# Reordering one iteration of a pipelined attention phase: row moves spread among the loads, and a division placed ahead of the second pair of maxima

## The chip, the core and the metric

One of the eight cores of a Trainium2 chip runs the whole program. The metric is the device time of one execution in microseconds; lower is better.

## What is computed

The input `x` is 32 sequences of 256 tokens of width 256, float32. The program is a small two-block network:

```
h  = cond_ffn(x)                      # one of 8 gated MLPs (hidden 512), picked per sequence
h  = h + attention(rmsnorm(h))        # 16 query heads, 4 key/value heads, head size 16, causal
h  = h + moe(rmsnorm(h))              # 8 experts 256x256, the best two per token, softmax of their logits
x1 = x + h
y  = lora(x1)                         # base projection and 8 low-rank ones mixed per sequence
x2 = x1 + experts(y) + shared(y)      # 16 experts, each takes its 32 best tokens per sequence; one shared MLP
```

Only the attention step matters here. For each sequence and head it is `softmax(mask(q k^T) / 4) v`, and then the output projection.

## The kernel before

The program has four stages one after the other: the conditional MLP, attention together with the routing and first part of the MoE, the low-rank and shared MLP, and the experts. The change is in the second, `attention_phase`, which takes roughly the stretch from 300 to 970 us.

**Its loop.** Each engine runs its own `body(i)`, written out for i = -2 to 31, and they meet at semaphores. One iteration works on several sequences at once, in a software pipeline. The norm, keys, values and queries are made for sequence i + 3, the scores and their maxima for i + 1, the exponentials and weighted values for i, the heads are turned and divided for i - 1 and the output projection, residual and routing logits done for i - 2. Every second iteration (i even, from 4 on) also does "picks": the choice of the two best experts for a pair of sequences. The scatters of rows to the MoE's sorted order, on the POOL queue, run in every iteration from i = 5.

**The scores, twice.** Maxima are taken from scores with the query on the partition (`scores(i, r)`, r = 0, 1, 2, lines L1771 and L1778), in six pieces of 128x1024: `maxima(s, r, h)`, L1292, reads two banks of the `ring` in PSUM. r = 0 and 1 belong to the second 128 tokens (q = 1), r = 2 to the first (q = 0). `split_max(s, q)` (L1297, L1299) parts the 16 maxima into a high and a low half; TensorE turns them (`turn_max(i, q)`, L1833, into `piece_b`); they are kept as `shift` (L1303 on VectorE, L1199 on ScalarE), and SP's DMAs (`move_shift`, L979) put them into spare rows of the query tile. `turned_scores(i, r)` (L1797, L1802) then has the key on the partition and the maximum already subtracted, so that ScalarE's exponential (L1179) gives the weights.

**Two shared banks.** `piece_a` and `piece_b` are one PSUM bank each. Who may write next is fixed by an order of use and counted by the semaphores `a_free` and `b_free`:

```
A_ORDER = (("out_proj", -2, B), ("values_q1", -1, B), ("heads_q0", -1, B), ("heads_q1", -1, B), ("q", 3, B), ("values_q0", 0, B))
B_ORDER = (("shift_q0", 0, B), ("norm_t", 3, B), ("h_t", -2, B), ("kv", 3, B), ("shift_q1", 1, B), ("route", -2, B + 1), ("out_t", -1, B))
```

So the queries ("q", products of `nt_hi`/`nt_lo` with `wqk`, lines L60 to L62 into `piece_a`) may begin when `divide(i, 1)` has read the turned heads of "heads_q1". And `turn_max(i, 1)` ("shift_q1") may write `piece_b` when `keep_kv` has read the keys and values of "kv". `keep_kv` on VectorE is two reductions into `v` (L696), then L698, then L700, which frees the bank. It stands behind `split_max(s, 1)` on its engine.

**The division.** `inverse_sums(i, q)` (L1310) takes the reciprocals of the softmax sums out of `piece_a`, `divide(i, q)` (L1315) multiplies the heads by them into `o`. `divide` waits for the semaphore of `inverse_sums`.

**TensorE's order** in the second half of an iteration: `heads(i, 1)`, `keys_values`, `turned_scores(i, 2)`, `queries` 0 and 1, `turn_max(i, 1)`, `scores(i, 2)`, with picks `prefix`, then `gate`, `turn_out` (L1844; it waits for `keep_logits`, L1392), `values(i, 0)`.

**SP's queue.** It issues, in order: `move_shift(i, 0)`; the load of `c0r` (L969, 256 KB, for `residual` of the next iteration) and of `x` (L974, 256 KB); the store of `sums` (L984, 256 KB); the load of `c0n` (L628, 256 KB) for sequence i + 5; eight moves of rows within the query tile of sequence i + 2 (`move_beside_low`, L735 and L736, 32 KB each), which wait first for ScalarE's `copy_low` (L719); `move_shift(i + 1, 1)`; and four `move_high` (L727).

Of the kernel before, what the change touches and what calls it, by code (L numbers as in the profile page):

```python
# [15 lines left out]
B, S, D = 32, 256, 256  # L16
# [48 lines left out]
NH, NKV, HD = 16, 4, 16  # L65
G = NH // NKV
VW = NKV * HD
HALF = 2 * HD
# [508 lines left out]
class Front:  # L577
# [148 lines left out]
            even, odd = slice(32 * g, 32 * g + HD), slice(32 * g + HD, 32 * g + HALF)  # L726
            sp.dma_start(q_t[even, 0, 1:G:2, :], q_t[odd, 0, 0:G:2, :]).then_inc(self.heads_in[b % 2], 16)  # L727

    def move_beside_low(self, sp, b, q_t):

        sp.wait_ge(self.q_lo_done, b + 1)
        q_t = q_t.bitcast(F32)
        for g in range(NKV):
            even, odd = slice(32 * g, 32 * g + HD), slice(32 * g + HD, 32 * g + HALF)
            sp.dma_start(q_t[even, 1, 1:G:2, :], q_t[odd, 0, 0:G:2, :]).then_inc(self.heads_in[b % 2], 16)  # L735
            sp.dma_start(q_t[odd, 1, 0:G:2, :], q_t[even, 0, 0:G:2, :]).then_inc(self.heads_in[b % 2], 16)  # L736


def beside(nc, out, width, rows, toks, weights, start):
# [13 lines left out]
def attention_phase(nc, sem, c0, at, front, x, sums, sorted_rows, results, routes, shared, we_source, later_weights, shared_sources, ended):  # L753

    with ExitStack() as ctx:
# [15 lines left out]
        q_t = [front.q_t[:], sb("q_t1", [P, 2, G, S], F32R)[:], *(t[:].rearrange("p (h j s) -> p h j s", h=2, j=G) for t in (shared.gu_lo, shared.gu_hi))]  # L771
# [125 lines left out]
        def later(i, n):  # L897
            return i[0], i[1] + n

        def exists(b):  # L900
            return not isinstance(b[0], int) or 0 <= 4 * b[0] + b[1] < B

        def times(a, b, c):

            return (4 * a) * b[0] + (a * b[1] + c)
# [55 lines left out]

        @block.sync
        def _(sp):
            def load_to_add(b):

                if exists(later(b, -2)):
                    sp.wait_ge(a_free, per_a("out_proj", b) + 1)
                    alone(sp)
                sp.dma_start(c0r[b[1] % 2][:], c0[bass.ds(times(1, b, 0), 1)].rearrange("b p t d -> (b p) t d")).then_inc(c0r_in[b[1] % 2], 16)  # L969
                n = b[1] % 4  # L970

                until(sp, sum_out[n], 16 * turn4(b))
                alone(sp)
                sp.dma_start(x_sb[n][:], x[bass.ds(times(1, b, 0), 1)].rearrange("b p t d -> (b p) t d")).then_inc(x_in[n], 16)  # L974

            def move_shift(b, q):
                sp.wait_ge(b_free, per_b(f"shift_q{q}", later(b, -q)) + 1)
                for h in range(2):
                    sp.dma_start(q_t[b[1] % 4].bitcast(F32)[HD + h:P:32, 0, :, q * P:(q + 1) * P], shift[q][h * NH:(h + 1) * NH, :].bitcast(F32)).then_inc(shift_in[q], 16)  # L979

            def store(b):
                sp.wait_ge(sum_done, times(1, b, 1))
                alone(sp)
                sp.dma_start(sums[bass.ds(times(1, b, 0), 1)].rearrange("b p t d -> (b p) t d"), x_sb[b[1] % 4][:]).then_inc(sum_out[b[1] % 4], 16)  # L984

            def clear_spare_tile(e):
                if e == 0:
                    sp.wait_ge(zeros_set, 1)
                at_ = EM * REGION + e * P
                sp.dma_start(sorted_rows[at_:at_ + P, :], zeros[:]).then_inc(zeros_out, 16)  # L990

            def load_later(n):
                if n < WE_PARTS:
                    sp.dma_start(part_of(routes.we, n), part_of(we_source, n)).then_inc(routes.we_in, 16)
                else:
                    dst, src, arrived = later_weights[n - WE_PARTS]
                    sp.dma_start(dst[:], src).then_inc(arrived, 16)

            def load_rows(s):
                if s == 0:  # L1000
                    sp.wait_ge(turned_done[NKV - 1], 3 * (B - 1))
                    sp.wait_ge(list_a_step, LIST_A)
                    for p in range(2):
                        sp.wait_ge(scattered[p], 64 * ((COUNTED + 1) // 2))
                if s == EARLY_STEPS:
                    sp.wait_ge(list_b_step, LIST_B)
                    sp.wait_ge(zeros_out, 16 * EM)
                    sp.wait_ge(cleared, 16 * EM)
                    for p in range(2):
                        sp.wait_ge(scattered[p], 64 * (B // 2))  # L1010
                word = nc.values_load(routes.tile_rows[0:1, s:s + 1], engines=(SP,), min_val=0, max_val=(1 << 20) - 1,
                                      skip_runtime_bounds_check_because="the word packs two tile numbers of ten bits")
                until(sp, so_turned_done, s - 7)
                for c in range(2):
                    at_ = nc.s_assert_within(P * ((word >> (10 * c)) & 1023), 0, SORTED - P, skip_runtime_bounds_check_because="the list holds tiles of sorted_rows alone")
                    sp.dma_start(rows_sb[s % 8][:, c, :], sorted_rows[bass.ds(at_, P), :]).then_inc(rows_in[s % 8], 16)

            def body(i):
                if i[1] == START:
                    for p in range(2):  # L1020
                        sp.wait_ge(front.c0_out[p], 16 * (PAIRS - p))
                    sp.wait_ge(front.c0_last, 16)
                    front.load(sp, 2)
                if exists(i):
                    move_shift(i, 0)
                if exists(later(i, -1)):
                    load_to_add(later(i, -1))
                if exists(later(i, -3)):
                    store(later(i, -3))
                if exists(later(i, 5)):  # L1030
                    front.load(sp, i[1] + 5)
                if exists(later(i, 2)):
                    front.move_beside_low(sp, i[1] + 2, q_t[(i[1] + 2) % 4])
                if exists(later(i, 1)):
                    move_shift(later(i, 1), 1)
                if exists(later(i, 3)):
                    front.move_high(sp, i[1] + 3, q_t[(i[1] + 3) % 4])
                if 0 <= i[1] - 4 < EM:
                    clear_spare_tile(i[1] - 4)
                if 0 <= i[1] - 12 < WE_PARTS + len(later_weights):  # L1040
                    load_later(i[1] - 12)

            over_batches(body)
            load_to_add((0, B - 1))
            for s in range(STEPS):
                load_rows(s)
                if s == 7:
                    store((0, B - 3))
                elif s == 4:
                    sp.wait_ge(values_done[1], NKV * (B - 1))  # L1050
                    sp.dma_start(shared.raw_places[0], shared_sources[0]).then_inc(shared.raw_in, 16)
                elif s == 10:
                    sp.wait_ge(values_done[1], NKV * B)
                    for place, source in zip(shared.raw_places[1:], shared_sources[1:]):
                        sp.dma_start(place, source).then_inc(shared.raw_in, 16)
                elif s == 12:
                    store((0, B - 2))
                elif s == 24:
                    store((0, B - 1))
            for s in range(LAST_STORES, STEPS):  # L1060
                sp.wait_ge(so_kept_done, s + 1)
                sp.dma_start(results[2 * P * s:2 * P * (s + 1), :].rearrange("(c p) d -> p c d", p=P), done_sb[s % 4]).then_inc(stored_last, 16)
            for n in range(4):
                sp.wait_ge(sum_out[n], 16 * B // 4)
                sp.wait_ge(stored[n], 16 * ((LAST_STORES - n + 3) // 4))
            sp.wait_ge(stored_last, 16 * (STEPS - LAST_STORES))
# [217 lines left out]
        def _(dve):  # L1284
            def maxima(b, r, h):
                dve.wait_ge(scores_done, times(12, b, 4 * r + 2 * h + 2))
                banks, groups = slot_pair(2 * r + 1, h)[:], slice(2 * h, 2 * h + 2)
                if r < 2:
                    out, src = neg_max[1][:, groups, 2 * r:2 * r + 2], banks.rearrange("p g (j s) -> p g j s", j=2)
                else:  # L1290
                    out, src = neg_max[0][:, groups, :], banks.rearrange("p g (j s) -> p g j s", j=G)
                nc.vector.tensor_reduce(out, src, AX_X, ALU.max, negate=True).then_inc(max_done, 2)  # L1292
# [275 lines left out]
            def body(i):  # L1568
# [48 lines left out]
                    inverse_sums(i, 1)  # L1617
                if picks:
                    mark_both(m_pick)
                if has_scores:  # L1620
                    maxima(s, 1, 1)
                if has_before:
                    divide(i, 1)
                if has_scores:
                    split_max(s, 1)
                if has_next:
                    front.keep_kv(dve, i[1] + 3, k_t[(i[1] + 3) % 4], v[(i[1] + 3) % 4])
# [1701 lines left out]
```

## Time and profile before

| | |
|---|---|
| median of 3 runs | 2151.74 us (2144.64 to 2154.61) |
| the profiled execution | 2150.04 us, its span 2148.4 us |
| busy, share of the span | PE 94%, weight loads 82%, DVE 65%, ACT 53%, POOL 45% |
| mean granted TensorE clock | 0.96 |
| DMA | 298.65 MB, mean 139 GB/s |

The names: PE is TensorE (PEld its weight loads), DVE is VectorE, ACT ScalarE, POOL GpSimd, SP the queue that issues most of the DMAs. Times inside the trace are microseconds from the start of the span. The end of a matmul is modelled. A bracket at the end of a row is idle time of the engine ahead of it, and what ended it. Where one tile's name stands for several buffers, as `sh_gu_lo`, `t_more_hi`, `k_t` or `sh_dn_hi` for the query and key tiles, the buffer changes from iteration to iteration and the work doesn't.

### The profile page before, as it was taken

What the parts mean: (1) busy time and instruction counts of PE and PEld (TensorE: products, weight loads), DVE (VectorE), ACT (ScalarE), POOL (GpSimd) and SP (SyncE); (2) the same over time, 40 slices, a digit from 0 to 9 for tenths busy, and PEclk for the clock granted to TensorE, in tenths of its full rate; (3) what the DMA queues carried; (4) which work ended last, traced back from release to release, by engine and by line L of the source; (5) the groups of instructions that cost most, each with busy time, mean ns of one, the idle gap of its engine ahead of it and who ended that gap; (6) DMA issues with size and microseconds to landing.
All of it is one profiled execution on the core that took longest, in us unless ns stands there. A gap on an engine that the chain in (4) does not pass through costs nothing. (4 is left out here: it accounts for less than half of the span.)

```text
span 2148.4 us, 51643 instructions
## 1 busy us (share of the span) xinstructions
PE 2013.1 (94%) x17928; PEld 1769.0 (82%) x17928; DVE 1390.4 (65%) x2818; ACT 1149.2 (53%) x2123; POOL 962.5 (45%) x1062
## 2 busy tenths in 40 slices
PE   7999978999999899989987999999999999999997
PEld 7999976666666666658987999999978888888886
DVE  7888855777777777765645777788745454545452
ACT  7777745666666666646552333344345454545452
POOL 0000002355555555645734444444255656565653
PEclk9999987899899999979998999999999999999999
DMA  8776622233333333317974444454245454545442
GB/s 296 268 264 256 251 62 57 65 111 105 100 119 101 120 101 107 99 62 258 313 248 143 148 150 137 152 178 146 79 118 118 90 117 90 117 89 117 90 88 30
DMA packets 148258, 298.65 MB, mean 139 GB/s; under 512 B 27377, under 2 KB 78322, under 8 KB 141810
## 3 DMA queue, kind: packets, MB, share of 16 engines
q1 hardware_dynamic: 98034, 186.18, 26.3%
q0 software_dynamic: 50048, 110.14, 20.1%
q8 instruction: 108, 1.77, 0.4%
q14 instruction: 68, 0.56, 0.1%
HBM read 187.17 MB, written 95.42 MB: 132 GB/s over the span
## 5 line engine op out<-in xcount | busy, mean ns | idle before, releaser
L1081 POOL TENSOR_SCALAR_AFFINE_SELECT weights_diag<-weights_diag 128x512 f32<-128x512 f32 x256 | 156.1, 636 | 251.1 <-ACT weights_diag L1179 250.9
L1292 DVE TENSOR_REDUCE neg_max<-ring 128x4 f32<-128x1024 f32 (+1 forms) x192 | 232.6, 1214 | 38.6 <-PE ring L1778 37.8
L3096 DVE TENSOR_TENSOR ex_hid<-ex_up_ps,gelu 128x512 f32<-128x512 f32 x128 | 86.9, 688 | 173.5 <-ACT gelu L3006 164.5
L3006 ACT ACTIVATE gelu<-ex_gate_ps 128x512 f32<-128x512 f32 x128 | 76.3, 596 | 189.0 <-PE ex_up_ps L62 188.0
L2429 POOL DMA_INDIRECT picked_rows<-results,lo_row_now x128 | 133.8, 1045 | 56.1 <-issue 29.7
L2958 POOL DMA_INDIRECT out<-c0n,row_put x64 | 101.0, 1578 | 117.2 <-ACT c0n L3022 107.1
L1089 POOL DMA_INDIRECT sorted_rows<-h_sb,row_now x128 | 126.9, 991 | 53.3 <-issue 32.2
L60 PE MATMUL ex_down_ps<-ex_dn_lo,ex_hid_hi 128*128 128x256 f32 x512 | 144.4, 282 | 2.8 <-issue 2.8
L61 PE MATMUL ex_down_ps<-ex_dn_hi,ex_hid_lo 128*128 128x256 f32 x512 | 144.4, 282 | 0.0
L62 PE MATMUL ex_down_ps<-ex_dn_hi,ex_hid_hi 128*128 128x256 f32 x512 | 144.2, 282 | 0.0
L1179 ACT ACTIVATE weights_diag<-ring 128x1024 f32<-128x1024 f32 x128 | 130.7, 1024 | 21.6 <-PE ring L1802 19.0
L360 POOL DMA_DIRECT2D c<-c_sb x31 | 17.2, 553 | 273.3 <-DVE c_sb L430 273.3
L3089 DVE TENSOR_TENSOR ex_xt_lo<-ex_turned,ex_xt_hi 128x512 fp32r<-128x512 f32 x64 | 41.2, 685 | 107.0 <-ACT ex_xt_hi L3000 91.3
L3013 ACT ACTIVATE ex_hid_hi<-ex_hid 128x512 fp32r<-128x512 f32 x128 | 79.1, 628 | 41.3 <-DVE ex_hid L3096 37.9
L60 PEld LDWEIGHTS ex_down_ps<-ex_dn_lo,ex_hid_hi 128*128 128x128 f32 x512 | 96.2, 188 | 4.6 <-issue 3.3
L2476 ACT ACTIVATE ht_hi<-turned 128x512 fp32r<-128x512 f32 x32 | 19.2, 599 | 149.9 <-PE turned L2763 149.9
L61 PEld LDWEIGHTS ex_down_ps<-ex_dn_hi,ex_hid_lo 128*128 128x128 f32 x512 | 96.3, 188 | 1.4
L62 PEld LDWEIGHTS ex_down_ps<-ex_dn_hi,ex_hid_hi 128*128 128x128 f32 x512 | 96.7, 189 | 0.0
L3101 DVE TENSOR_TENSOR ex_hid_lo<-ex_hid,ex_hid_hi 128x512 fp32r<-128x512 f32 x128 | 86.8, 688 | 7.4 <-ACT ex_hid_hi L3013 2.2
L2440 POOL DMA_DIRECT2D out<-out_sb x31 | 23.4, 756 | 138.5 <-DVE out_sb L2618 131.8
L60 PE MATMUL ps_up<-x_lo,ug_hi 128*128 128x256 f32 x256 | 73.4, 287 | 11.7 <-DVE ug_lo L438 11.0
L1824 PE MATMUL piece_a<-weights_diag,v 128*32 128x512 f32 x512 | 82.1, 719 | 1.7 <-DVE h_sb L1339 1.2
(457 smaller groups left out, 7876.7 us busy)
## 6 DMA issues: line engine op xcount, KB each, us to landing
ug_raw<-in_w_ug SPq DMA_DIRECT2D x32, 1028.0 KB, 4.9
dn_raw<-in_w_dn SPq DMA_DIRECT2D x32, 640.0 KB
q_t<-sorted_rows SPq DMA_DIRECT2D x136, 128.0 KB
moe_w<-in_expert_gu SPq DMA_DIRECT2D x16, 1024.0 KB
results<-c0n POOLq DMA_DIRECT2D x33, 256.0 KB
x_raw<-in_x_t SPq DMA_DIRECT2D x32, 256.0 KB, 5.2
c0n<-c SPq DMA_DIRECT2D x32, 256.0 KB
c0r<-c SPq DMA_DIRECT2D x32, 256.0 KB
```

Source lines behind the costliest of these rows:

```text
L60: nc.tensor.matmul(out, lhs_hi, rhs_lo, start=start, stop=False)
L61: nc.tensor.matmul(out, lhs_lo, rhs_hi, start=False, stop=False)
L62: return nc.tensor.matmul(out, lhs_hi, rhs_hi, start=False, stop=stop)
L1081: nc.gpsimd.affine_select(part, part, [[0, G], [1, P]], ALU.is_ge, 0.0, base=0, channel_multiplier=-1).then_inc(kept_done, 1)
L1089: nc.gpsimd.indirect_dma_start(out=sorted_rows, out_offset=to, in_=h_sb[b[1] % 4][:, t, :], in_offset=None).then_inc(scattered[b[1] % 2], 16)
L1179: nc.scalar.activation(tile[:, 2 * h:2 * h + 2, :], slot_pair(2 * r, h)[:], ACT.Exp).then_inc(exp_done, 2)
L1292: nc.vector.tensor_reduce(out, src, AX_X, ALU.max, negate=True).then_inc(max_done, 2)
L1824: last = nc.tensor.matmul(piece_a[32 * g:32 * g + 32, :], v[b[1] % 4][:, k, g, :], tile[:, g, :], start=(c == 0), stop=(c == len(parts) - 1))
L2429: nc.gpsimd.indirect_dma_start(out=picked[par][:, n, :], out_offset=None, in_=results, in_offset=bass.IndirectOffsetOnAxis(ap=row_now[par] ...
L2958: nc.gpsimd.indirect_dma_start(out=out_rows, out_offset=bass.IndirectOffsetOnAxis(ap=at, axis=0), in_=eo[c][n], in_offset=None, compute_op ...
L3096: nc.vector.tensor_tensor(hid[f % 2][:], up_ps[f % 2][:], gelu[f % 2][:], ALU.mult).then_inc(hid_done, 1)
L3101: nc.vector.tensor_tensor(hid_lo[c][:, f, :], hid[f % 2][:], hid_hi[c][:, f, :].bitcast(F32), ALU.subtract).then_inc(hid_lo_done, 1)
```

## The change

It has two parts.

On SP, the eight moves of `move_beside_low` are split into four calls of two. They are issued between the other transfers: two moves, `c0r`, two moves, `x`, two moves, the store, two moves, `c0n`. The wait for `copy_low` is in the first call and so stands ahead of the `c0r` load now. `load_to_add` becomes `load_first` (`c0r`) and `load_second` (`x`).

On VectorE, `divide(i, 1)` goes ahead of `maxima(s, 1, 1)`. The order was: reciprocal, `mark_both` (with picks), maxima, divide, `split_max`. It is: reciprocal, `mark_both`, divide, maxima, `split_max`.

```
-    def move_beside_low(self, sp, b, q_t):
-
-        sp.wait_ge(self.q_lo_done, b + 1)
+    def move_beside_low(self, sp, b, q_t, g):
+
+        if g == 0:
+            sp.wait_ge(self.q_lo_done, b + 1)
         q_t = q_t.bitcast(F32)
-        for g in range(NKV):
-            even, odd = slice(32 * g, 32 * g + HD), slice(32 * g + HD, 32 * g + HALF)
-            sp.dma_start(q_t[even, 1, 1:G:2, :], q_t[odd, 0, 0:G:2, :]).then_inc(self.heads_in[b % 2], 16)
-            sp.dma_start(q_t[odd, 1, 0:G:2, :], q_t[even, 0, 0:G:2, :]).then_inc(self.heads_in[b % 2], 16)
+        even, odd = slice(32 * g, 32 * g + HD), slice(32 * g + HD, 32 * g + HALF)
+        sp.dma_start(q_t[even, 1, 1:G:2, :], q_t[odd, 0, 0:G:2, :]).then_inc(self.heads_in[b % 2], 16)
+        sp.dma_start(q_t[odd, 1, 0:G:2, :], q_t[even, 0, 0:G:2, :]).then_inc(self.heads_in[b % 2], 16)
...
                 if exists(i):
                     move_shift(i, 0)
+                def move_beside_low(g):
+                    if exists(later(i, 2)):
+                        front.move_beside_low(sp, i[1] + 2, q_t[(i[1] + 2) % 4], g)
+
+                move_beside_low(0)
                 if exists(later(i, -1)):
-                    load_to_add(later(i, -1))
+                    load_first(later(i, -1))
+                move_beside_low(1)
+                if exists(later(i, -1)):
+                    load_second(later(i, -1))
+                move_beside_low(2)
                 if exists(later(i, -3)):
                     store(later(i, -3))
+                move_beside_low(3)
                 if exists(later(i, 5)):
                     front.load(sp, i[1] + 5)
-                if exists(later(i, 2)):
-                    front.move_beside_low(sp, i[1] + 2, q_t[(i[1] + 2) % 4])
                 if exists(later(i, 1)):
                     move_shift(later(i, 1), 1)
...
                 if picks:
                     mark_both(m_pick)
-                if has_scores:
-                    maxima(s, 1, 1)
                 if has_before:
                     divide(i, 1)
                 if has_scores:
+                    maxima(s, 1, 1)
                     split_max(s, 1)
```

## Rows read from the trace of the kernel before

**Rows 1.** Busy time by engine over the steady stretch; then clock, DMA share, GB/s.

```profile
430.00:930.00 500.00, 457.00 (x5985) 331.64 (x5982) 365.67 (x960) 324.99 (x640) 275.57 (x355) 0.96 0.35 106
```

**Rows 2.** TensorE's waits, 430 to 930 us: total us, times, longest.

```profile
PE piece_b L1844 <- DVE logits L1392: 12.4, 24, 0.9
PE piece_a L60 <- DVE o L1315: 11.4, 18, 0.8
```

**Rows 3.** Timeline of VectorE, an iteration with picks: start, length, line, operation.

```profile
709.64 0.25 DVE L1310 RECIPROCAL rinv<-piece_a 128x16 f32<-128x16 f32 x1
709.80 0.47 DVE L1368 TENSOR_TENSOR chosen<-one_hot 128x32 bf16<-128x32 f32 x1
710.20 1.21 DVE L1292 TENSOR_REDUCE neg_max<-ring 128x4 f32<-128x1024 f32 x1
711.33 0.41 DVE L1315 TENSOR_TENSOR o<-piece_a,rinv 128x256 f32<-128x256 f32 x1
711.66 0.16 DVE L1297 TENSOR_TENSOR max_parts<-neg_max,nothing 128x16 fp32r<-128x16 f32 x1
...
712.86 0.48 DVE L700 SCALAR_TENSOR_TENSOR t_more_hi<-t_more_hi,k_rows,piece_b 128x256 fp32r<-128x256 f32 x1
...
715.41 1.23 DVE L1292 TENSOR_REDUCE neg_max<-ring 128x8 f32<-128x1024 f32 x1 [0.18 <-PE ring L1778]
```

**Rows 4.** Timeline of TensorE, the same iteration.

```profile
710.77 0.41 PE L1802 MATMUL ring<-sh_gu_lo,sh_dn_hi 32*128 32x256 f32 x8
711.79 0.39 PE L60 MATMUL piece_a<-nt_lo,wqk_hi 128*128 128x256 f32 x1 [0.62 <-DVE o L1315]
...
713.19 0.28 PE L62 MATMUL piece_a<-nt_hi,wqk_hi 128*128 128x256 f32 x1
713.39 0.28 PE L1833 MATMUL piece_b<-at_ident,max_parts 128*32 128x128 f32 x1
```

**Rows 5.** Timeline of VectorE, the next iteration, without picks.

```profile
729.89 0.25 DVE L1310 RECIPROCAL rinv<-piece_a 128x16 f32<-128x16 f32 x1
730.06 1.16 DVE L1292 TENSOR_REDUCE neg_max<-ring 128x4 f32<-128x1024 f32 x1
731.14 0.41 DVE L1315 TENSOR_TENSOR o<-piece_a,rinv 128x256 f32<-128x256 f32 x1
731.46 0.17 DVE L1297 TENSOR_TENSOR max_parts<-neg_max,nothing 128x16 fp32r<-128x16 f32 x1
```

**Rows 6.** Timeline, another iteration without picks, the end of its scores and the maxima.

```profile
692.95 0.72 PE L1778 MATMUL ring<-maskb,at_placeb 32*128 32x512 bf16 x16
...
693.97 1.21 DVE L1292 TENSOR_REDUCE neg_max<-ring 128x8 f32<-128x1024 f32 x1
```

**Rows 7.** Timelines of TensorE and VectorE in an early iteration (i = 3).

```profile
401.17 0.27 PE L62 MATMUL piece_a<-nt_hi,wqk_hi 128*128 128x256 f32 x1
401.88 0.28 PE L1833 MATMUL piece_b<-at_ident,max_parts 128*32 128x128 f32 x1 [0.43 <-DVE sh_dn_hi L700]
...
401.34 0.48 DVE L700 SCALAR_TENSOR_TENSOR sh_dn_hi<-sh_dn_hi,k_rows,piece_b 128x256 fp32r<-128x256 f32 x1
```

**Rows 8.** Timeline of SP's issues, and of ScalarE's `copy_low`, one iteration.

```profile
700.99 0.38 SPq L969 DMA_DIRECT2D c0r<-c  x1
...
702.84 0.65 SPq L735 DMA_DIRECT2D q_t<-q_t  x1
...
707.40 0.59 SPq L736 DMA_DIRECT2D q_t<-q_t  x1
714.05 1.20 SPq L979 DMA_DIRECT2D sh_gu_hi<-shift  x2
...
700.19 0.62 ACT L719 ACTIVATE q_t<-q_t 128x512 fp32r<-128x512 f32 x1
```

**Rows 9.** Busy time of two iterations without picks, cut at L1303; columns as rows 1.

```profile
678.90:699.40 20.50, 19.10 (x240) 13.32 (x239) 14.15 (x34) 12.82 (x27) 10.79 (x14) 0.92 0.38 118
...
719.80:739.20 19.40, 17.74 (x240) 12.86 (x239) 14.18 (x35) 13.04 (x27) 10.77 (x14) 1.00 0.37 113
```

More of the change, by code:

```diff
@@ L963, in _, with load_first @@
         def _(sp):
-            def load_to_add(b):
+            def load_first(b):
                 if exists(later(b, -2)):
@@ L969, in load_to_add, with load_second @@
                 sp.dma_start(c0r[b[1] % 2][:], c0[bass.ds(times(1, b, 0), 1)].rearrange("b p t d -> (b p) t d")).then_inc(c0r_in[b[1] % 2], 16)
+            def load_second(b):
                 n = b[1] % 4
@@ L1043, in _ @@
             over_batches(body)
-            load_to_add((0, B - 1))
+            load_first((0, B - 1))
+            load_second((0, B - 1))
             for s in range(STEPS):
```

## The prediction

> **What bounds the kernel now.** I take the profiled execution at its own time: a span of 2148.4 us in a run of 2150.0, against a median of 2151.7 (the table above); what I add is small, so it is added to the median. The change lies wholly in the attention phase, so the second view is the busy time of its steady part: TensorE is busy 457 of 500 us, VectorE 366, ScalarE 325, at a mean clock of 0.96 [rows 1]. No engine is full; TensorE's order sets the pace and the question is what it waits for. The third view is TensorE's waits: two kinds matter here: for `keep_logits` before `turn_out` (12.4 us in 24 waits) and for `divide` before the queries (11.4 us in 18) [rows 2]. The last one is what the edit on VectorE touches. The two other engines' order around it I read from the timelines of two neighbouring iterations, one with picks (even) and one without (odd).
>
> In the even one `maxima(s, 1, 1)` takes 710.20 to 711.41 and `divide` 711.33 to 711.74 [rows 3]; TensorE has finished `turned_scores(2)` at 711.18 and stands 0.62 us until `divide` is done, then makes the twelve query products, the last of them starting at 713.19, then `turn_max(i, 1)` at 713.39 [rows 4]. But `turn_max` writes `piece_b` and must also wait for the end of `keep_kv`, whose last operation, L700, runs 712.86 to 713.34 [rows 3]: 0.05 us before it starts. So the queries and `keep_kv` arrive together. The early iteration [rows 7] shows which wait holds when they don't: there the last query starts at 401.17, `turn_max` could follow some 0.2 us later as in [rows 4], yet it starts at 401.88, 0.43 us of idle put down to L700, which ran 401.34 to 401.82. From `turn_max` on the order is tight: `scores(2)`, the maxima that wait for it (0.18 us of idle, [rows 3]), the logits after the maxima, and the 0.5 us wait of `turn_out` for them [rows 2].
>
> **Part one: the divide ahead of the second maxima.** It adds nothing; it moves 0.41 us of work ahead of 1.21 us.
> What it gives: in the even iteration `divide` can follow L1368, so it starts at 710.20 instead of 711.33. Done at 710.61, it is ahead of `turned_scores(2)`, and the queries start 0.6 us earlier. In the odd iteration the same: it now starts at 731.14 [rows 5]. That is 0.6 us of TensorE's idle gone at that place.
> What is late next: `turn_max(i, 1)`. Its queries are now ready at about 712.8, but `keep_kv` stands behind `split_max`, and that behind both moved operations. The sum of their work is the same, so L700 doesn't end earlier. The 0.6 us stand again ahead of `turn_max`, and its `shift`, ScalarE's `keep_q`, `low_q` and `scores(2)` all hang on it. Gain passed on: 0.
> What it costs: today the maxima are followed by an operation that doesn't need them, and the operations overlap at their seams. L1310 ends at 730.14, the maxima behind it start at 730.06; they end at 731.22, `divide` starts at 731.14; it ends at 731.55, L1297 starts at 731.46 [rows 5]. In the new order `divide` needs the reciprocal just ahead of it, and `split_max` the maxima just ahead of it. A wait on the instruction just before leaves no overlap, about 0.04 us of gap instead. Odd iteration, counted from the start R of L1310 at 729.89: now L1297 starts at R+1.57. New: reciprocal to R+0.25, `divide` R+0.29 to R+0.70, maxima from R+0.62 at their undisturbed 1.22 (1.21 in [rows 3], 1.16 here), to R+1.84, L1297 at R+1.88. Later by 0.31 us. Even iteration: L1368 stands between reciprocal and divide, so only the second seam opens. Now L1297 starts 1.46 us after the maxima's start [rows 3]; new: divide 0 to 0.41, maxima 0.33 to 1.55, L1297 at 1.59. Later by 0.13 us. The 0.04 is an estimate (after [rows 3]: L700 ends 713.34, TensorE starts on it at 713.39); with 0 and with 0.1 us the two figures are 0.09 and 0.23, or 0.19 and 0.43.
> Passed on: L700 and `turn_max` move by as much, `scores(2)` with them, and so the maxima that wait for it. In some odd iterations those maxima don't wait for the scores: at 693.97 they start 0.3 us after the scores' end at 693.67 [rows 6], behind `low_q`, so of the 0.31 about half is left.
> Sum: the pair stands in 30 iterations, in 28 of them with `keep_kv` behind it. 13 even ones with picks: 13 x 0.13 = 1.7. 15 without: 10 x 0.31 = 3.1, and 5 like [rows 6], by my count over the timelines, x 0.15 = 0.8. The last two, where `turn_max` waits for `split_max` itself, 0.4. Together +6 us. Bounds: 3 us (seam gap 0) to 9 us (0.1). Below nothing is excluded only if `turn_max` doesn't wait for L700, which is a rival.
>
> The Trainium skill, "VectorE: DVE Perf Modes", section "The DRAIN you can't avoid", says that a next operation waits for the pipe to empty whatever it depends on, and that the semaphore between chained operations costs nothing extra. By that the seams would cost the same in either order and the sum were 0. Rows 6 disagree: three seams in a row begin 0.08 to 0.09 us before the end of the operation ahead.
>
> **Part two: the moves between the loads.** The same twelve DMAs are issued by the same queue, SP's; only their order changes. The eight moves of an iteration take 0.59 to 0.65 us each, 702.84 to 707.99, behind four transfers issued from 700.99 on [rows 8]. New: two moves, `c0r`, two, `x`, two, store, two, `c0n`. The four large ones are issued 1.3, 2.6, 3.9 and 5.2 us later, the first moves 1.9 us earlier. Who waits for them: `c0r` is read by `residual` one iteration on, and `c0n` by `square_sums` one on, 19 to 20 us later [rows 9]; `x` and the store later still. The moves are read by `scores` of the next iteration, over 10 us after the last issue. The wait on `q_lo_done` now stands ahead of the loads: `copy_low` (L719) ends at 700.81, before SP is done with the shift moves that stand ahead [rows 8], so it costs nothing. What stands behind in the queue is `move_shift(i+1, 1)`: SP is idle from 707.99 to 714.05 ahead of it [rows 8], and 6.1 us cover any of this. Without that cover every late move would delay `turned_scores(0)`. None of TensorE's large waits is for a DMA [rows 2]. POOL's queue isn't passed. I take 0; bounds: one issue of 0.6 us saved or lost in each of 28 iterations if a queue that I can't see from here matters, 17 us either way, which I hold unlikely.
>
> **Rivals.**
> 1. *The gain passes.* If `turn_max` follows the queries and not `keep_kv`, the 0.6 us are gained: 28 x (0.6 - 0.05) = 15 us, 2136. For it: in [rows 4] the start 0.2 us behind the last query would also fit. Against it: [rows 7], with 0.43 us of wait for L700. Chance 0.08.
> 2. *The seams cost nothing.* 2152. For it: the sum of work is unchanged. Against it: [rows 5]. Chance 0.17.
> 3. *The clock.* An iteration without picks takes 20.5 us at a granted clock of 0.92 (part of it at the lower level, 1.2 GHz) and 19.4 at 1.00 [rows 9]: a fall costs 1.1 us. Of the 24 iterations in [rows 1] nine hold one. TensorE's idle of 0.6 us moves from ahead of the queries to behind them, nearer to the idle ahead of `turn_out`. If ten or so more iterations then fall, 2157 + 11 = 2168: chance 0.15; this one decides for slower. If about eight fewer do, 2157 - 9 = 2148: 0.10. The Trainium skill, "TensorE: Matmul & The Clock Gate", Part 1, states that the array runs at half clock after it was idle; the rows show both levels, but not what triggers a fall here.
> 4. *The spread moves free something.* With the loads no longer in one burst, POOL's scatters or the shift moves land sooner: 0.3 us an iteration, 9 us, 2143 at best with the seams' cost hidden. Nothing in the waits speaks for it. Chance 0.05.
>
> **The numbers.** Forecast: 2157 us, chance 0.45, its own range 2153 to 2161. With the rivals: 2144 to 2168 leaves out the first rival, part of the fourth and the far part of the third. A measurement of this kernel tells about 0.5% (11 us) from no change: the three runs lie 10 us apart. Faster by more, under 2141: rival 1 and a little of 4, 0.10. Slower by more, over 2162.5: rival 3 and the forecast's tail, 0.20. Within: 0.70.
>
> **What the profile after should show.** TensorE's wait for `divide` ahead of the queries gone or under 2 us in all; in its place a wait of L1833 for L700 of 0.5 to 0.9 us in nearly every iteration, 15 us or more in all. L1297 starts 0.04 us after the maxima's end, and in odd iterations `divide` 0.04 after L1310's. The stretch from L1310 to the end of L700 longer by 0.1 (even) and 0.3 us (odd). The wait of `turn_out` for the logits unchanged. On SP the eight moves in pairs between four transfers, and idle time of 5 us or more ahead of L979. The forecast is wrong if L1833 starts earlier relative to `turned_scores(2)` than now, if the number of iterations with a clock under 1.00 changes by more than four, or if a wait on a DMA appears on an engine.

## The result, and the profile after

The changed kernel takes 2172.18 us, median of 24 runs (2157.43 to 2342.24), against 2152.4 of the kernel before in as many (2143.46 to 2169.75). The ratio is 1.0087, 95% interval 1.0070 to 1.0104: slower by 0.9%, some 19 us. One of the 24 runs, 2342 us at a mean clock of 0.786, and three runs of other kernels (3363, 3807 and 4856 us) were far slower than the rest, and the ratios and the table below are without them; the next slowest of the changed kernel is 2183.25. The forecast of 2157 and its range, which ended at 2168, are missed.

Its profiled execution took 2174.8 us, with a span of 2173.2 and a mean clock of 0.950 (before 2148.4 and 0.96). The steady stretch first, as [rows 1]: us, busy time of PE, PEld, DVE, ACT and POOL, granted clock, DMA share, GB/s.

```profile
430.00:930.00 500.00, 458.99 (x5695) 328.03 (x5693) 353.83 (x916) 309.65 (x614) 263.31 (x340) 0.91 0.34 102
```

In the same 500 us TensorE issues 5695 instructions where it issued 5985, 5% fewer, and yet is as busy: 459 us against 457. The clock says why: 0.91 against 0.96. In the trace's record of the clock the lower level (1.2 GHz) begins 19 times in this stretch, 92 us in all; before it was 10 times and 37 us. That is one of the signs of being wrong that the prediction named.

TensorE's waits in the stretch, as [rows 2]: total us, times, longest.

```profile
PE piece_b L1843 <- ACT weights_full L1190: 11.9, 15, 1.1
PE piece_b L1854 <- DVE logits L1403: 10.5, 23, 0.9
...
PE piece_b L1843 <- DVE sh_dn_lo L700: 1.6, 2, 0.9
PE piece_b L1843 <- DVE k_t L700: 1.5, 2, 1.0
PE piece_b L1843 <- DVE sh_dn_hi L700: 1.1, 1, 1.1
PE piece_b L1843 <- DVE t_more_hi L700: 0.9, 1, 0.9
```

The queries' wait for `divide` is gone. In its place `turn_max` (L1843 here, L1833 before) waits in 21 of these iterations, 17 us. Most of it is put down to ScalarE's exponential L1190, but `turn_max` doesn't wait for an exponential; that one only ends at nearly the same time. The timelines name the right one: `turn_max` starts 0.06 us after the end of L700 in 22 of the 23 iterations 5 to 27. VectorE in an iteration with picks, as [rows 3]:

```profile
803.52 0.24 DVE L1321 RECIPROCAL rinv<-piece_a 128x16 f32<-128x16 f32 x1
803.69 0.48 DVE L1379 TENSOR_TENSOR chosen<-one_hot 128x32 bf16<-128x32 f32 x1
804.09 0.41 DVE L1326 TENSOR_TENSOR o<-piece_a,rinv 128x256 f32<-128x256 f32 x1
804.42 1.21 DVE L1303 TENSOR_REDUCE neg_max<-ring 128x4 f32<-128x1024 f32 x1
805.66 0.18 DVE L1308 TENSOR_TENSOR max_parts<-neg_max,nothing 128x16 fp32r<-128x16 f32 x1
...
806.87 0.48 DVE L700 SCALAR_TENSOR_TENSOR t_more_hi<-t_more_hi,k_rows,piece_b 128x256 fp32r<-128x256 f32 x1
```

TensorE in the same iteration, as [rows 4]; a bracket is idle time ahead of the row:

```profile
804.66 0.42 PE L1812 MATMUL ring<-sh_gu_lo,sh_dn_hi 32*128 32x256 f32 x8
805.01 0.38 PE L60 MATMUL piece_a<-nt_lo,wqk_hi 128*128 128x256 f32 x1
...
806.41 0.28 PE L62 MATMUL piece_a<-nt_hi,wqk_hi 128*128 128x256 f32 x1
807.41 0.28 PE L1843 MATMUL piece_b<-at_ident,max_parts 128*32 128x128 f32 x1 [0.72 <-ACT weights_full L1190]
...
810.92 0.66 PE L1854 MATMUL piece_b<-at_ident,o 128*128 128x128 f32 x4 [0.44 <-DVE logits L1403]
```

The queries now follow `turned_scores(2)` with no gap. Then TensorE stands 0.72 us, until L700 has ended at 807.35 and `turn_max` starts at 807.41. The stretch from the reciprocal's start to L700's end is 3.83 us, against 3.70 in [rows 3]. The next iteration, without picks, as [rows 5]:

```profile
823.64 0.25 DVE L1321 RECIPROCAL rinv<-piece_a 128x16 f32<-128x16 f32 x1
823.92 0.42 DVE L1326 TENSOR_TENSOR o<-piece_a,rinv 128x256 f32<-128x256 f32 x1
824.26 1.22 DVE L1303 TENSOR_REDUCE neg_max<-ring 128x4 f32<-128x1024 f32 x1
825.51 0.17 DVE L1308 TENSOR_TENSOR max_parts<-neg_max,nothing 128x16 fp32r<-128x16 f32 x1
```

And the two iterations cut as [rows 9], at the `shift` copy (L1314 here):

```profile
793.30:813.80 20.50, 18.33 (x251) 13.57 (x251) 15.78 (x46) 13.61 (x28) 11.74 (x15) 1.00 0.38 106
813.80:835.20 21.40, 19.82 (x241) 13.93 (x240) 14.55 (x35) 13.07 (x27) 10.76 (x14) 0.88 0.34 96
```

SP's issues in the first of them, the last pair of moves' end, the `c0n` load and the next shift moves, as [rows 8]:

```profile
801.70 0.67 SPq L736 DMA_DIRECT2D q_t<-q_t  x1
802.42 0.59 SPq L628 DMA_DIRECT2D c0n<-c  x1
808.02 1.21 SPq L981 DMA_DIRECT2D sh_gu_hi<-shift  x2
```

SP is idle for 5.0 us ahead of L981 (L979 before), so its new order delays nothing. Of the two iterations, the first ran at the full clock and took 20.5 us, where such iterations took 20.4 before (median). The second, without picks, holds a stretch at the lower level and takes 21.4 us instead of 19.4.

### The profile page after: what moved, and what is told of

Read it like the earlier page. It is cut to its first block and busy times, and to the rows that moved or that the text cites. A ratio compares the mean times of both kernels' runs of the same rounds, so it can differ in the third digit from the quotient of the medians.

```text
span 2173.2 us, 51643 instructions
## 1 busy us (share of the span) xinstructions
PE 2032.6 (94%) x17928; PEld 1778.5 (82%) x17928; DVE 1397.6 (64%) x2818; ACT 1148.7 (53%) x2123; POOL 959.8 (44%) x1062
## 5 line engine op out<-in xcount | busy, mean ns | idle before, releaser
L1303 DVE TENSOR_REDUCE neg_max<-ring 128x4 f32<-128x1024 f32 (+1 forms) x192 | 233.5, 1219 | 39.5 <-PE ring L1788 39.1
L1190 ACT ACTIVATE weights_diag<-ring 128x1024 f32<-128x1024 f32 x128 | 130.7, 1024 | 22.4 <-PE ring L1812 20.3
L1834 PE MATMUL piece_a<-weights_diag,v 128*32 128x512 f32 x512 | 88.1, 768 | 2.8 <-DVE h_sb L1350 1.9
```

The costliest lines, as they stand in the source:

```text
L1190: nc.scalar.activation(tile[:, 2 * h:2 * h + 2, :], slot_pair(2 * r, h)[:], ACT.Exp).then_inc(exp_done, 2)
L1834: last = nc.tensor.matmul(piece_a[32 * g:32 * g + 32, :], v[b[1] % 4][:, k, g, :], tile[:, g, :], start=(c == 0), stop=(c == len(parts) - 1))
```

## The experiments

Every run of every kernel comes with its span and its mean clock. The table has the means of both, then the ratio to before with its 95% interval, and in the last column how many us the span lies off the line through the runs of before, at equal clock (± its standard error). That line is fitted to all runs together, one slope and one offset for each kernel: 15.5 us for 0.01 of clock (standard error 0.6), and single runs scatter by 2.4 us about it.

| kernel | clock | span | ratio (95%) | at equal clock |
|---|---|---|---|---|
| before (77 runs) | 0.9593 | 2150.3 | 1 | 0 |
| changed kernel (25 runs) | 0.9504 | 2169.7 | 1.0087 (1.0070 to 1.0104) | +5.6 ± 0.8 |
| dve_part | 0.9517 | 2166.6 | 1.0088 (1.0056 to 1.0119) | +4.5 ± 1.1 |
| sp_part | 0.9595 | 2147.1 | 0.9981 (0.9960 to 1.0003) | -2.9 ± 0.8 |
| filled | 0.9590 | 2156.6 | 1.0031 (1.0011 to 1.0051) | +5.9 ± 0.8 |
| out_filled | 0.9700 | 2133.2 | 0.9917 (0.9899 to 0.9935) | -0.4 ± 1.2 |
| both_filled | 0.9674 | 2144.5 | 0.9975 (0.9956 to 0.9994) | +6.8 ± 0.9 |
| after_out_filled | 0.9607 | 2152.7 | 1.0012 (0.9998 to 1.0026) | +4.5 ± 0.7 |
| out_wait | 0.9588 | 2153.0 | 1.0008 (0.9984 to 1.0032) | +1.9 ± 0.8 |
| mid_swap | 0.9555 | 2147.9 | 0.9996 (0.9977 to 1.0014) | -8.3 ± 0.8 |
| late_swap | 0.9521 | 2151.0 | 1.0001 (0.9984 to 1.0019) | -10.5 ± 0.9 |
| late_swap_filled | 0.9658 | 2128.1 | 0.9894 (0.9871 to 0.9918) | -12.0 ± 1.1 |
| scatter_last | 0.9562 | 2164.4 | 1.0064 (1.0037 to 1.0091) | +9.3 ± 1.0 |

Of the changed kernel's 19.4 us the line gives 13.8 to the clock (0.9504 against 0.9593) and leaves 5.6 for the order.

**Each part alone.** dve_part is the VectorE hunk of the diff above on the kernel before, sp_part the SP hunks.

> The kernel before with the order on VectorE alone changed (divide ahead of the second maxima); SP's queue stays as it was. Theory 1, the VectorE order moves TensorE's idle time to between the queries and turn_max, and the lower clock follows from it: the time is that of the changed kernel, 1.007 to 1.010 of before, and about 18 falls of the clock stand in 430 to 930 us, as in the changed kernel (before: 10). Theory 2, the seams cost what was forecast and the falls come from SP's new order: 1.002 to 1.004, about 10 falls. In both, turn_max waits for the end of keep_kv in nearly every iteration.

> The kernel before with SP's order alone changed (moves in pairs between the transfers). Theory 1: no change, 0.998 to 1.002, 10 falls of the clock in 430 to 930 us, TensorE's waits for divide ahead of the queries as before (about 11 us). Theory 2 (the falls or a delay come from SP's order): 1.005 or more, with 15 falls or more.

Measured: 1.0088 and 0.9981. The VectorE order alone has the whole loss, and the lower clock with it. In dve_part's profile the falls are 19; in sp_part's, which was one of its slowest runs (span 2158.5 where the median is 2147), they are also 19, so a count in one profile says little here, and the mean clock over the runs is the measure: 0.9595, that of before. SP's order is worth nothing that the ratio can tell, 3 us for the better at most by the line. At equal clock the parts don't add up (+4.5 and -2.9 against the changed kernel's +5.6), so these 3 us aren't shown to be had in it.

**Filling the gap ahead of `turn_max`.** On the changed kernel:

```
                 if has_scores:
+                    if has_next:
+                        ring_free(times(12, i, 20), times(12, i, 8))
+                        for _ in range(5):
+                            nc.tensor.matmul(slot(5, 0)[:, 0:S], front.at.wqk_hi[:, 0, 0, :], front.nt_hi[:, 0, :], start=True, stop=True)
                     turn_max(i, 1)
```

> The changed kernel with five more products of 128x128 by 128x256 between the queries and turn_max, written to a bank that scores(2) overwrites; they add work that nobody reads. A product of the queries starts each 0.127 us, so five take 0.64 us of an idle time of 0.75 to 0.9 us: nothing that waits is moved. Theory 1, it is the idle time at that place that brings the falls of the clock: they go back to about 10 in 430 to 930 us and the time to 1.002 to 1.004 of before, although TensorE does more. Theory 2, the falls have another cause: 1.008 to 1.010, as the changed kernel. If the products delay turn_max, more than that.

Measured: 1.0031, at a clock of 0.9590. Five products an iteration that nobody reads take away 0.56 points of the 0.87, some 12 us, and the falls are 11 in its profile. In the stretch of [rows 1] TensorE is now busy 467 us, at 0.95:

```profile
430.00:930.00 500.00, 467.26 (x5988) 341.43 (x5984) 364.48 (x948) 317.82 (x632) 269.50 (x347) 0.95 0.36 104
```

The wait for L700 ends where it did: `turn_max` starts 3.89 and 3.62 us after the reciprocal (medians with and without picks), in dve_part 3.88 and 3.62; only TensorE does something in it. What is left, 5.9 us at equal clock, is the forecast's own sum of 6.

**Filling the other gap, and the control.** On the kernel before, three products ahead of `turn_out`; out_wait is the same without the two lines of the loop. On the changed kernel, after_out_filled has these three and both_filled these and the five.

```
                 if has_before:
+                    if has and has_next:
+                        take_a("values_q0", i)
+                        for _ in range(3):
+                            nc.tensor.matmul(piece_a[:, 0:S], front.at.wqk_hi[:, 0, 0, :], front.nt_hi[:, 0, :], start=True, stop=True)
                     turn_out(i)
```

> The kernel before with three more products of 128x128 by 128x256 (0.36 us) between gate and turn_out, where TensorE is idle for 0.5 us in nearly every iteration; written to piece_a, which values(0) overwrites. Nobody reads them. Theory 1, any idle time of TensorE that is filled raises the mean clock: the clock of the whole program rises above the 0.9585 of before and the time falls to 0.994 to 0.998. Rival: only the idle time between the queries and turn_max counted, because of where it stands among the other gaps, or the clock's falls come from somewhere else: 1.000, at the same clock; if the products delay turn_out, up to 1.002.

> The control for out_filled: the kernel before with the wait that the three products needed (for low_q to have read piece_a) moved ahead of turn_out, but without the products. If it is TensorE's work that raised the clock: no change, 0.998 to 1.002 at a clock of 0.9585. If the moved wait changed something else that made out_filled faster: 0.992.

> The changed kernel with both fillings: five products ahead of turn_max and three ahead of turn_out. If the change costs 6 us by its seams and the rest by the clock, this kernel runs at the clock of out_filled (0.969) and takes its 2136 us plus 6: 2142, 0.993 to 0.997 of before. If the seams cost nothing and the clock all of it: 2136. If the change has a cost that no clock takes away and that is larger than the seams: 2148 or more.

> The changed kernel with the three products ahead of turn_out alone; the idle time between the queries and turn_max stays. Two accounts of the clock. Each gap counts by itself: the gap ahead of turn_max still brings falls, the clock is between that of the changed kernel (0.952) and 0.969, and the time 2150 to 2160. The two gaps count together, as one stretch of little work from the queries to values(0): filling either is enough, and the time is that of both_filled or below, 2142.

out_filled is the surprise: 0.9917, faster than was expected, at 0.9700. Its profile:

```profile
430.00:930.00 500.00, 463.25 (x6138) 338.67 (x6133) 373.32 (x976) 327.58 (x644) 278.90 (x360) 0.98 0.34 107
```

The row of the three products, and that `turn_out` follows them at once:

```profile
721.26 0.26 PE L750 MATMUL piece_b<-gate,at_ht_hi 128*128 128x16 f32 x1
721.37 0.61 PE L1948 MATMUL piece_a<-nt_hi,wqk_hi 128*128 128x256 f32 x3
722.04 0.66 PE L1844 MATMUL piece_b<-at_ident,o 128*128 128x128 f32 x4
```

No wait got shorter by anything that the iteration hangs on: `turn_out` still starts 0.06 us after the logits, and the iterations with picks take 20.41 us in the median where they took 20.43. The gain is that those without picks take 19.06 instead of 20.10: in the whole stretch the lower level stands twice now instead of ten times. The control without the products is at the clock of before and 2 us slower at equal clock, so it is TensorE's work that does it and not the moved wait. The five products of filled had no such control; `turn_max` starting where it did speaks against an effect of their wait.

The last two kernels tell whether the gaps count together. On the changed kernel (0.9504) filling the gap ahead of `turn_out` alone gives a clock of 0.9607, filling both 0.9674, so each gap counts by itself: the first account, with a time of 2155 where it said 2150 to 2160. And at the higher clock the change still costs what it did: both_filled stands 11 us above out_filled, of which the line gives 4 to the clock (0.9674 against 0.9700) and leaves 7 for the order. Its ratio, 0.9975, is just outside the forecast for that clock.

**Can the 0.6 us be had after all?** `turn_max` is put among the scores, and ScalarE keeps the queries before the shift. mid_swap, on the changed kernel; late_swap has `c == 3`, and late_swap_filled has the three products ahead of `turn_out` besides.

```
# scores(i, r), in the loop over the heads
                 for c, j in enumerate(heads_):
+                    if r == 2 and c == 2:
+                        turn_max(i, 1)
# TensorE's body
                 if has_scores:
-                    turn_max(i, 1)
                     scores(i, 2)
# ScalarE's body: keep_q now ahead of keep_shift
```

> The changed kernel, with turn_max moved between the second and the third of the four heads of scores(2), and on ScalarE keep_q ahead of keep_shift, so that neither the scores nor low_q stands behind turn_max. If the 0.6 us won at the queries are lost only because turn_max waits for keep_kv, then scores(2) starts about 0.8 us earlier, the maxima behind it start 1.0 us earlier, and with 28 iterations the time is 28 x 1.0 below the changed kernel or more, with fewer falls of the clock: 0.985 to 0.998 of before. Rival: something else in the iteration sets the pace (the moves of the later shift rows, or VectorE's sum of work), and the gain is given back at turned_scores(0) or at the maxima: 1.005 or more.

> As mid_swap, but turn_max stands ahead of the last of the four heads of scores(2). In mid_swap turn_max still waits for keep_kv in odd iterations (the first half of the scores has started 12.09 us after the iteration's start, turn_max at 13.3), and the second half of the scores waits behind it. If that wait is what is left of the loss, the maxima behind scores(2) start 0.3 to 0.5 us earlier than in mid_swap in odd iterations and the time is 3 to 10 us below mid_swap: 0.994 to 0.998 of before. Rival: keep_shift comes later, so that prefix and gate, which need the bank it frees, wait instead: 1.000 or more.

> late_swap and the three products ahead of turn_out together. If order and clock add: the gain of the one and of the other, 0.988 to 0.996 of before. If they are one effect (no idle time is left whose filling helps): the better of the two.

mid_swap takes 0.9996: some 20 us below the changed kernel, but not below before, since it also runs at a lower clock (0.9555). At equal clock it is 8 us better than before and 14 better than the changed kernel, half of the 28 that were expected: the maxima behind `scores(2)` start 0.45 us earlier than in dve_part in both kinds of iteration (medians, from the reciprocal's start), and not 1.0. late_swap didn't bring the further 3 to 10 us in time (1.0001, in its rival's range), but not by the rival's way: no wait of prefix or gate stands in its profile. Its maxima start another 0.13 to 0.19 us earlier, where 0.3 to 0.5 were expected; that is some 2 us at equal clock, given back by a clock of 0.9521. So both forecasts took the gain too large and missed the clock. With the gap ahead of `turn_out` filled the order comes through: 0.9894, 2128.7 us, the best kernel of this study, ahead of both the kernel before and the changed one. Against out_filled (0.9917) the intervals overlap, so in time it isn't shown that the two gains add; at equal clock it stands 12 us below before where out_filled is level, and its iterations at the full clock take 19.92 and 18.84 us (with picks and without) where out_filled's take 20.41 and 19.06. In its iteration `turn_max` stands between two parts of the scores, with no bracket on it:

```profile
677.29 0.89 PE L1783 MATMUL ring<-sh_dn_hi,sh_gu_lo 16*128 16x128 f32 x24
678.19 0.29 PE L1845 MATMUL piece_b<-at_ident,max_parts 128*32 128x128 f32 x1
678.41 0.44 PE L1783 MATMUL ring<-sh_dn_hi,sh_gu_lo 16*128 16x128 f32 x8
```

**A side question, POOL's scatters.** On the kernel before:

```
+                if exists(later(i, -2)):
+                    add_x(later(i, -2))
                 if exists(later(i, -5)):
                     scatter(later(i, -5), 1)
-                if exists(later(i, -2)):
-                    add_x(later(i, -2))
```

> The kernel before with POOL's second pair of scatters behind add_x instead of ahead of it, about 1.3 us later; nothing else. In the trace of before, products of TensorE that end 1.4 to 2.8 us after the start of a pair of scatters are seen by the other engines only about 2.9 us after it. Theory H, their completion is held back by the scatters: the pair now starts near 12.6 us, so keep_shift and keep_q, which wait for products done near 14 us, start about 15.4 instead of 14.5, low_q and the maxima with them, and the time grows by 0.5 to 1.0 us in each of 26 iterations: 1.006 to 1.012 of before. Rival: the late arrival has nothing to do with the scatters: 0.998 to 1.002, keep_shift as before.

The time is in the range of theory H (1.0064), and theory H is wrong: in all iterations from 5 to 27 `keep_shift` starts 0.03 to 0.04 us after the end of `turn_max`, where before it was up to 0.56 us late in some. The median of before is 0.09, so the cause of those late starts stays open. Something else costs the time here. `add_x`, in the timeline of POOL:

```profile
712.11 1.26 POOL L1094 TENSOR_TENSOR x_sb<-x_sb,h_sb 128x512 f32<-128x512 f32 x1
```

`divide` and `split_max`, in the timeline of VectorE at the same time:

```profile
712.65 0.41 DVE L1315 TENSOR_TENSOR o<-piece_a,rinv 128x256 f32<-128x256 f32 x1
712.98 0.43 DVE L1297 TENSOR_TENSOR max_parts<-neg_max,nothing 128x16 fp32r<-128x16 f32 x1
```

L1297 takes 0.43 us instead of 0.16 [rows 3] and ends 0.04 us after `add_x`. The two meet in 23 iterations between 420 and 940 us; in every one L1297 takes 0.35 to 1.02 us and ends 0.04 us after `add_x`. Everything to `turn_max` comes later by 0.3 to 0.4 us (medians). The Trainium skill, "SBUF — State Buffer", section "SBUF: two separate sides", says that GpSimd and a VectorE operation with two SBUF inputs share a port pair which one of them holds for its whole instruction; the rows agree.

## Why the prediction was wrong

The step that failed is the clock: the sum of +6 us has no term for it, that is 0 us, and rival 3, which had it, was held at 0.15. It measured 13.8 of the 19.4 us. The waits and the seams of the two parts held, nearly to the hundredth.

- *`turn_max` is late next, gain passed on: 0.* Right. The queries start 0.68 us after `turned_scores(2)` begins (medians over iterations 5 to 27; before 1.36), `turn_max` 0.06 us after L700 in both kernels, and rival 1 is out.
- *The seams.* Right. Later by 0.13 us in iterations with picks and 0.31 without was forecast for the stretch from the reciprocal to L700. The medians are 3.83 against 3.70 in dve_part, filled and both_filled, and 3.56 against 3.25, in every kernel with the new order. (In the changed kernel's own profile the even one is 3.93.) `divide` starts 0.03 to 0.04 us behind the reciprocal's end and `split_max` behind the maxima's, as estimated.
- *Their sum, +6 us.* Right in size: 5.6 us at equal clock in the changed kernel, and 4.5, 4.5, 5.9 and 6.8 in the four others with this order and TensorE's order kept. The parts were less right: at the full clock an iteration of both_filled is 0.25 us longer than one of out_filled with picks (medians 20.67 and 20.41) and without (19.31 and 19.06) alike, where 0.13 and 0.31 or less were to be passed on, so a part of the agreement is luck. The bounds of 3 and 9 us don't come out of the prediction's own figures either; they give some 4 and 8.5. Rival 2 (nothing) is out: the order of the same operations cost time. The Trainium skill, "VectorE: DVE Perf Modes", section "The DRAIN you can't avoid", from which the prediction drew a sum of 0, itself adds that a next operation which is not held starts earlier. The three seams that the prediction sets against it show just that, by 0.08 to 0.09 us; they stand in [rows 5], not in [rows 6].
- *SP's part, 0.* Right within the error, with 3 us of gain possible. Rival 4 forecast 9.
- *The wait of `turn_out`.* Unchanged in size, 0.44 against 0.43 us.
- *The clock.* Wrong. The text had the mechanism, that TensorE's idle time moves from ahead of the queries to behind them, and priced a fall rightly: 1.1 us, where 15.5 us for 0.01 of clock are 0.36 us for each us at the lower level, or 1.2 for a fall of 3.4 us. It had the size too: ten more falls, 2157 + 11 = 2168. It held that case for one in seven, because nothing in the rows said that a gap of the same length would weigh more in the new place. In dve_part the clock's share is 11.8 of 16.3 us (0.0076 of clock), the seams' 4.5; in the changed kernel, over its 25 runs, 13.8 and 5.6 of 19.4. That the idle time there brings the falls is shown by filled: with it filled, the clock goes back from 0.9504 to 0.9590 and the falls from 19 to 11.

What should have moved the chance is in [rows 9] and [rows 2]. Nine of 24 iterations already held a fall and the others did not, in a loop that is the same each time: I read that as a kernel at an edge, where a small rearrangement of the gaps decides, and either way. The Trainium skill, "TensorE: Matmul & The Clock Gate", Part 1, "A second HAM failure mode: psum-queue depth-cycling", tells of a kernel whose clock goes up and down because TensorE is idle briefly and often; filled and out_filled agree that gaps of 0.4 to 0.9 us do it.

What stays open: why the idle time weighs more between the queries and `turn_max` than ahead of the queries. TensorE's two stretches add up to nearly the same in both kernels, not quite (before 1.36 and 0.20 us, after 0.68 and 1.1, start to start): after, they are 0.1 to 0.3 us longer, by the seams. How much of the lower clock comes from the new place and how much from this added idle time, no run separates. Filling the gap ahead of the queries wasn't tried, nor filling the one within `scores(i, 1)`. That last is the largest of TensorE's waits before, and [rows 2] leave it out; before and after:

```profile
PE ring L1771 <- ACT weights_diag L1179: 12.9, 12, 1.2
PE ring L1781 <- ACT weights_diag L1190: 7.4, 8, 1.3
```

## What to carry to other kernels

When a loop on TensorE shows the lower clock in some iterations and not in others, the kernel stands at an edge: treat every move of an idle gap as a change of the clock, and price it with the row of an iteration at either level before anything else. Compare variants at equal clock, by span against mean clock over many runs, which separates what the order costs from what the clock does. Where a gap can't be closed, harmless products in it are a cheap test, and here a gain of 0.8% by themselves; and when a wait is removed, look up what the next instruction on the engine waits for, and move that one too.

## What the runs showed of the hardware

- Work that nobody reads made the kernel faster: three products of 0.12 us each in a wait of 0.5 us raised the mean clock from 0.959 to 0.970 and took 17 us off 2150 (out_filled).
- The mean clock of one execution explains most of the scatter between runs of one kernel: the runs of before went from 0.952 to 0.967, and their spans follow the line to 2.4 us.
- A VectorE operation that follows its input's producer directly starts 0.03 to 0.04 us after its end; one that doesn't need it starts 0.08 us before ([rows 5] against the rows above).
- An add of 1.26 us on POOL held up a 0.16 us operation on VectorE with two SBUF inputs until 0.04 us after its end, in each of 23 iterations of scatter_last.
